# A graph layer in one core: one placement product per streamed unit with two PSUM banks, and the second aggregation in 64-row TensorE tiles

### Which function is being tuned?

```python
edge_index = jnp.stack([src, dst])
x = _layernorm(x + _L0_gnn_ref(x, edge_index, edge_attr_128, ...))   # mean of edge_attr per dst, then an MLP
x = _layernorm(x + _L1_gnn_ref(x, edge_index, ...))                  # sum of x[src] per dst, then an MLP
# L0
e_sum = jax.ops.segment_sum(edge_attr, col, num_segments=N_NODES)
cnt = jax.ops.segment_sum(ones, col, num_segments=N_NODES)
out = jnp.concatenate([x, e_sum / jnp.maximum(cnt, 1.0)[:, None], u[batch]], axis=1)
return jax.nn.relu(out @ W1 + b1) @ W2 + b2
# L1
agg = jax.ops.segment_sum(x[src], dst, num_segments=n)
h = (1.0 + eps) * x + agg
h = jax.nn.relu(_bn(h @ W1 + b1, g1, beta1, m1, v1))
return _bn(h @ W2 + b2, g2, beta2, m2, v2) + x
```

### What does the change do?

In the stream, the window sums and the counts (now an extra column, one product per edge column with a vector of ones) go into one of two PSUM banks in turn. The transpose and the four count products are replaced by two products with a constant 0/1 matrix `place` (128 x 70), which turn the sums and put each of the four windows at its offset; one add of 2 x 70 columns then replaces four adds of 2 x 32. The first layer's hidden products use two PSUM banks and not four. In the second aggregation every product contracts over 64 partitions: a build product of 98 columns becomes two of 49, one for the lower and one for the upper 64 rows, into different banks; a sum product of 256 columns becomes four of 128. The high one-hot has half the elements. The fp16 high and low halves of `x` are both scaled by 4096 and summed in one accumulator; VectorE adds the lower rows' part to `x` from PSUM, ScalarE copies the upper rows' part and GpSimd adds it. The low half of `x` is made in one VectorE operation and no longer by GpSimd and ScalarE. The core of the diff:

```diff
-NHOT = 4
+NHOT = 3
...
+XSCALE = 4096.0
...
-        hid_ps = [psB[0][:, 0, :], psB[0][:, 1, :], psB[1][:, 0, :], psB[1][:, 1, :]]
-        seg_ps = psC[0][:, 0:D]
-        turn_ps = psC[1][:, 0:2 * P]
+        wide_ps = [psB[0][:, 0, :], psB[0][:, 1, :], psB[1][:, 0, :], psB[1][:, 1, :]]
+        hid_ps = wide_ps[0:2]
+        seg_ps = [psB[1][:, i, 0:D + 1] for i in range(2)]
+        turn_ps = [psC[0], psC[1]]
...
         def tile_hi(dve, t, tb):
             nc.vector.tensor_tensor(
                 out=hi_hot[:, tb, :, :, :],
-                in0=tile_of(slot, t)[:, PAIRS:SLOTW].rearrange("p (g n) -> p g n", n=2).unsqueeze(2).to_broadcast(
-                    [P, PAIRS, TILES, 2]),
-                in1=hi_iota[:, :, :].unsqueeze(1).to_broadcast([P, PAIRS, TILES, 2]),
+                in0=tile_of(slot, t)[:, PAIRS:SLOTW].rearrange("p (g q) -> p g q", q=Q).unsqueeze(2).to_broadcast(
+                    [P, PAIRS // Q, TILES, Q]),
+                in1=hi_iota[:, :, :].unsqueeze(1).to_broadcast([P, PAIRS // Q, TILES, Q]),
                 op=ALU.is_equal).then_inc(hi_ready, 1)
...
                 pe.wait_ge(evacuated, 8 * t + g + 1)
                 for k in range(GP):
                     pair = g * GP + k
-                    last = nc.tensor.matmul(
-                        psB[g % 2][:, k // 4, (k % 4) * P:(k % 4) * P + 2 * TILES], lo_hot[:, tb, pair // Q, :, pair % Q],
-                        hi_hot[:, tb, pair, :, :].rearrange("p h n -> p (h n)"), start=True, stop=True)
+                    for n in range(2):
+                        half = slice(n * SLOTS, (n + 1) * SLOTS)
+                        last = nc.tensor.matmul(
+                            psB[g % 2][:, n, k * TILES:(k + 1) * TILES], lo_hot[half, tb, pair // Q, :, pair % Q],
+                            hi_hot[half, tb, pair // Q, :, pair % Q], start=True, stop=True)
                 last.then_inc(built, 1)
                 if also is not None and g:
                     also(g)
...
-                    psB[g % 2][:, :, :].rearrange("p a (k c) -> p (a k) c", c=P)[:, :, 0:2 * TILES].rearrange(
-                        "p k (h n) -> p h k n", n=2),
+                    psB[g % 2][:, :, 0:GP * TILES].rearrange("p n (k h) -> p h k n", h=TILES),
                     ACT.Copy).then_inc(evacuated, 1)
...
                     pe.wait_ge(sums_ready, t - 1)
+                    pe.wait_ge(half_ready, t - 1)
             steps = range(TILES) if part is None else range((part - 1) * SUM_STEP, part * SUM_STEP)
             for h in steps:
-                last = nc.tensor.matmul(psC[2 + tb][:, 0:2 * D], counts16[:, tb, h, :],
-                                        x16[:, h, :, :].rearrange("p a f -> p (a f)"), start=(h == 0),
-                                        stop=(h == TILES - 1))
+                for a in range(2):
+                    for r in range(2):
+                        half = slice(r * SLOTS, (r + 1) * SLOTS)
+                        last = nc.tensor.matmul(psC[2 * tb + r][:, 0:D], counts16[half, tb, h, :], x16[half, h, a, :],
+                                                start=(h == 0 and a == 0), stop=(h == TILES - 1 and a == 1))
             if steps[-1] == TILES - 1:
                 last.then_inc(summed, 1)
 
         def tile_sums_act(act, t, tb):
             act.wait_ge(summed, TWO + t + 1)
             act.wait_ge(z_ready, t + 1)
-            nc.scalar.activation(sums[:, tb, 0:D], psC[2 + tb][:, 0:D], ACT.Copy)
-            nc.scalar.activation(sums[:, tb, D:2 * D], psC[2 + tb][:, D:2 * D], ACT.Copy,
-                                 scale=1.0 / LOSCALE).then_inc(sums_ready, 1)
-
-        def tile_sums_pool(pool, t, tb):
+            nc.scalar.activation(sums[:, tb, :], psC[2 * tb + 1][:, 0:D], ACT.Copy).then_inc(sums_ready, 1)
+
+        def tile_half(dve, t, tb):
+
+            dve.wait_ge(summed, TWO + t + 1)
+            nc.vector.scalar_tensor_tensor(out=tile_of(zn, t), in0=tile_of(xn, t), scalar=one_eps[:, :],
+                                           in1=psC[2 * tb][:, 0:D], op0=ALU.mult, op1=ALU.add).then_inc(half_ready, 1)
+
+        def tile_z(pool, t, tb):
+            pool.wait_ge(half_ready, t + 1)
             pool.wait_ge(sums_ready, t + 1)
-            nc.gpsimd.tensor_tensor(out=sums[:, tb, 0:D], in0=sums[:, tb, 0:D], in1=sums[:, tb, D:2 * D],
-                                    op=ALU.add).then_inc(sums_added, 1)
-
-        def tile_z(dve, t, tb):
-
-            dve.wait_ge(sums_added, t + 1)
-            nc.vector.scalar_tensor_tensor(out=tile_of(zn, t), in0=tile_of(xn, t), scalar=one_eps[:, :],
-                                           in1=sums[:, tb, 0:D], op0=ALU.mult, op1=ALU.add).then_inc(z_ready, 1)
...
+            def low_part(s, b):
+                dve.wait_ge(s["hi_copied"], b + 1)
+                nc.vector.scalar_tensor_tensor(
+                    out=x16[:, b * BT:(b + 1) * BT, 1, :], in0=block_of(xn, b), scalar=XSCALE,
+                    in1=x16[:, b * BT:(b + 1) * BT, 0, :], op0=ALU.mult, op1=ALU.subtract).then_inc(s["split_done"], 1)
...
             def expand(u):
                 act.wait_ge(hot16_ready, u + 1)
                 if u >= 2:
                     act.wait_ge(seg_mm, u - 1)
-                nc.scalar.activation(
-                    onehot[:, u % 2, :, :, :].rearrange("p h (e q) w -> p (h e) q w", q=2),
-                    hot16[:, u % NHOT, :, :, :].rearrange("p e w q -> p e q w"), ACT.Copy).then_inc(onehot_ready, 1)
+                nc.scalar.activation(onehot[:, u % 2, :, :, :], hot16[:, u % NHOT, :, :, :].rearrange("p h w j -> p h j w"),
+                                     ACT.Copy).then_inc(onehot_ready, 1)
 
             def copy_unit(u):
                 act.wait_ge(seg_mm, u + 1)
                 if u >= 2:
                     act.wait_ge(seg_turned, u - 1)
-                nc.scalar.activation(seg[:, u % 2, :], seg_ps, ACT.Copy).then_inc(seg_copied, 1)
+                nc.scalar.activation(seg[:, u % 2, :], seg_ps[u % 2], ACT.Copy).then_inc(seg_copied, 1)
...
             def hot(u):
                 if u >= NHOT:
-                    dve.wait_ge(seg_turned, u - NHOT + 1)
+                    dve.wait_ge(seg_mm, u - NHOT + 1)
                 if u == UNITS - 1:
                     dve.wait_ge(tail_masked, 1)
                 nc.vector.tensor_tensor(
                     out=hot16[:, u % NHOT, :, :, :],
-                    in0=rel16[:, u * UG * EPP:(u + 1) * UG * EPP].rearrange("p (e q) -> p e q", q=2).unsqueeze(
-                        2).to_broadcast([P, UG * EPP // 2, WIN, 2]),
-                    in1=win16[:, :, :].unsqueeze(1).to_broadcast([P, UG * EPP // 2, WIN, 2]), op=ALU.is_equal
+                    in0=rel16[:, u * UG * EPP:(u + 1) * UG * EPP].rearrange("p (h j) -> p h j", j=EPP).unsqueeze(
+                        2).to_broadcast([P, UG, WIN, EPP]),
+                    in1=win16[:, :, :].unsqueeze(1).to_broadcast([P, UG, WIN, EPP]), op=ALU.is_equal
                 ).then_inc(hot16_ready, 1)
 
             def add(u):
                 base = dve.value_load(first_i[0:1, u:u + 1], min_val=0, max_val=N - 1)
                 dve.wait_ge(seg_turned, u + 1)
-                for h in range(UG):
-                    if u or h:
-                        dve.wait_ge(group_added, u * UG + h)
-                    span = acc[:, 0:2, bass.ds(base + OFFSETS[h], WIN)]
-                    nc.vector.tensor_tensor(
-                        out=span, in0=span,
-                        in1=turn_ps.rearrange("p (a c) -> p a c", a=2)[:, :, h * WIN:(h + 1) * WIN], op=ALU.add
-                    ).then_inc(group_added, 1)
+                if u:
+                    dve.wait_ge(group_added, u)
+                span = acc[:, 0:2, bass.ds(base, SPAN)]
+                nc.vector.tensor_tensor(
+                    out=span, in0=span, in1=turn_ps[u % 2][:, 0:2 * SPAN].rearrange("p (a c) -> p a c", a=2), op=ALU.add
+                ).then_inc(group_added, 1)
...
+                    if is_tile(t - 2):
+                        tile_half(dve, t - 2, tb)
+                    if is_tile(t + 1):
                         tile_hi(dve, t + 1, 1 - tb)
-                    if is_tile(t - 2):
-                        tile_z(dve, t - 2, tb)
...
+            step(nc.vector.memset(place[:, :], 0.0))
+            for h in range(UG):
+                rows_h = slice(h * WIN, (h + 1) * WIN)
+                last = nc.vector.tensor_copy(place[rows_h, OFFSETS[h]:OFFSETS[h] + WIN], ident[rows_h, rows_h])
+            last.then_inc(place_made, 1)
...
             def products(u):
                 pe.wait_ge(edges_in[u % RING], (u // RING) * 16 + (16 if u < UNITS - 1 else 16 * (UG - 1)))
                 pe.wait_ge(onehot_ready, u + 1)
-                if u:
-                    pe.wait_ge(seg_copied, u)
+                if u >= 2:
+                    pe.wait_ge(seg_copied, u - 1)
                 for j in range(EPP):
                     for h in range(UG):
```

(128 more changed lines are left out.)

47 lines of the change are left out of this document (15 added, 32 removed).

### What does the profiler show before the change?

The page is one execution under the profiler, slowest core; times in us unless marked ns, Lnnn a source line. Parts: engine busy times, 40 slices in busy tenths (PEclk is TensorE's granted clock), DMA queues, the critical chain, the costliest instruction groups (busy, mean ns, idle before and its releaser), DMA issues.

```text
span 892.4 us, 25061 instructions
## 1 busy us (share of the span) xinstructions
PE 741.1 (83%) x10078; PEld 619.2 (69%) x10078; DVE 661.1 (74%) x1100; ACT 505.1 (57%) x883; POOL 277.7 (31%) x146
## 2 busy tenths in 40 slices
PE   1865877878687877763999999999999999999872
PEld 1554555566555565542899999999999999998652
DVE  5475464645546364638899999999999999997187
ACT  2322434443443435334878878878878878878431
POOL 5210303113030403061234434334344344343221
PEclk9868998979799999965999999999999999999996
DMA  9987999988889789200000000000000000000022
GB/s 295 329 302 252 387 319 317 323 280 314 313 311 341 284 318 311 94 10 2 1 2 0 0 0 0 0 0 0 0 0 0 0 0 0 0 0 1 1 62 82
DMA packets 65673, 117.20 MB, mean 131 GB/s; under 512 B 3891, under 2 KB 11149, under 8 KB 65585
## 3 DMA queue, kind: packets, MB, share of 16 engines
q1 hardware_dynamic: 64033, 114.63, 36.9%
q0 software_dynamic: 1568, 1.61, 0.6%
HBM read 113.03 MB, written 4.03 MB: 131 GB/s over the span
## 4 chain that ended last, share of the span: by engine, by line
PE 62%; DVE 14%; issue 11%; ACT 5%; POOL 3%; DMA 2%; DVEq 2%; SPq 0%; POOLq 0%; ACTq 0%
PE psC L344 29%; PE psB L317 16%; PE psC L1217 8%; DVE acc L886 4%; POOL sources L561 3%; PE psC L1226 2%; DVE hot L872 2%; ACT xn L683 2%; PE psB L1274 1%; PE psB L1276 1%; DVE zn L1185 1%; DVE stats L1175 1%; DVE zn L846 1%; DVEq L886 1%; PE psC L1231 1%
## 5 line engine op out<-in xcount | busy, mean ns | idle before, releaser
L328 ACT ACTIVATE acc<-psB 128x784 f16<-128x784 f32 x392 | 315.0, 823 | 78.3 <-PE psB L317 77.5
L344 PE MATMUL psC<-acc 128*128 128x256 f16 x2401 | 322.5, 273 | 0.0
L359 POOL TENSOR_TENSOR sources<-sources 128x128 f32<-128x128 f32 x49 | 164.7, 3361 | 256.0 <-ACT sources L354 256.0
L344 PEld LDWEIGHTS psC<-acc 128*128 128x128 f16 x2401 | 217.8, 98 | 23.5
L294 DVE TENSOR_TENSOR ring<-zn,lo_iota 128x8192 bf16<-128x8192 bf16 x49 | 216.8, 4425 | 9.5 <-PE psB L317 6.1
L317 PE MATMUL psB<-index,ring 128*128 128x98 bf16 x3136 | 199.5, 208 | 9.9 <-ACT acc L328 7.6
L886 DVE TENSOR_TENSOR acc<-acc,psC 128x64 f32 x404 | 89.4, 221 | 157.3 <-PE psC L1231 107.2
L317 PEld LDWEIGHTS psB<-index,ring 128*128 128x128 bf16 x3136 | 176.8, 98 | 23.9 <-ACT acc L328 10.6
L1217 PE MATMUL psC<-ring,onehot 128*32 128x128 f32 x3232 | 130.8, 311 | 66.9 <-ACT seg L643 63.1
L302 DVE TENSOR_TENSOR index<-zn,hi_iota 128x6272 bf16<-128x6272 bf16 x49 | 181.1, 3696 | 5.9 <-PE psB L1276 5.9
L635 ACT ACTIVATE onehot<-hot 128x512 f32<-128x512 bf16 x101 | 63.4, 629 | 197.6 <-DVE hot L872 197.6
(11 more groups left out here) (160 smaller groups left out, 572.8 us busy)
## 6 DMA issues: line engine op xcount, KB each, us to landing
ring<-in_edge_attr SPq DMA_DIRECT2D x100, 1024.0 KB, 6.9
out_rows<-zn SPq DMA_DIRECT2D x6, 448.0 KB
src_pad<-in_src SPq DMA_DIRECT2D x1, 805.5 KB
sources<-src_pad,start_i POOLq DMA_INDIRECT x49, 4.5
zn<-in_dst SPq DMA_DIRECT2D x1, 768.0 KB
ring<-in_edge_attr SPq DMA_DIRECT2D x1, 512.0 KB
ring<-in_edge_attr SPq DMA_DIRECT2D x2, 256.0 KB
w1a_s<-in_L_gnn_W SPq DMA_DIRECT2D x1, 384.0 KB, 5.4
```

The source lines that it names most:

```text
L328: nc.scalar.activation(counts16[:, tb, :, 2 * GP * g:2 * GP * (g + 1)].rearrange("p h (k n) -> p h k n", n=2), psB[g % 2][:, :, :].rearran ...
L344: last = nc.tensor.matmul(psC[2 + tb][:, 0:2 * D], counts16[:, tb, h, :], x16[:, h, :, :].rearrange("p a f -> p (a f)"), start=(h == 0), s ...
L359: nc.gpsimd.tensor_tensor(out=sums[:, tb, 0:D], in0=sums[:, tb, 0:D], in1=sums[:, tb, D:2 * D], op=ALU.add).then_inc(sums_added, 1)
```

### What were the times without the change?

| | |
|---|---|
| median of 3 runs | 891.3 us (890.28 to 892.55) |
| profiled execution | 894.15 us, span 892.4 us |
| TensorE matmul busy | 741.1 us (83%), 10078 instructions |
| TensorE weight load busy | 619.2 us (69%), overlaps the matmuls |
| VectorE busy | 661.1 us (74%) |
| ScalarE busy | 505.1 us (57%) |
| GpSimd busy | 277.7 us (31%) |
| mean granted TensorE clock | 0.922 of full speed |
| bytes moved by DMA | 117.20 MB, mostly in the first 380 us |

### What happened to the run time?

Run time went up by 6.2%.

The kernel after takes 947.51 us (median of 4 runs, 944.98 to 948.68); the kernel before, run beside it, 891.92 us. The ratio is 1.0619, 95% interval 1.0588 to 1.065: slower by 6%. The forecast was 855 us.

What follows compares the result with a forecast made beforehand. It took TensorE, always busy in the second aggregation, as the bound there, with ScalarE the floor afterwards, and DMA at 0.90 to 0.92 in the stream. 891 - 30 (aggregation) - 6 (stream) = 855 us, range 825 to 915.

Steps and rivals of the forecast that it cites:

- the danger case: Second aggregation: 324 products each pay load and issue in series, 10.2 us per tile, ending near 975 us; slower: 0.28.
- The pace of the 64-row products: Second aggregation: a node tile would take about 7.75 us, where it took 8.38 us before.
- the forecast's own terms: Second aggregation: sums of 5.23 us plus build products of 2.6 to 3.2 us, 7.8 to 8.4 us per tile.
- The build products: Second aggregation, TensorE: 128 per tile at 20 to 25 ns each, 2.6 to 3.2 us.
- The sums: Second aggregation, TensorE: unchanged at 5.23 us per tile if row halves run side by side, 98 pairs of 128 columns.
- the new floor: Second aggregation, ScalarE: eight evacuations of 823 ns, one copy and small gaps, about 7.2 us per tile.
- The saving of the part by itself: Second aggregation: at about 7.75 us per tile, 30 us saved in all.
- The stream: Stream at DMA share 0.90 to 0.92: the shorter chain returns only part of the idle tenth of 345 us, 6 us.

Runs made afterwards that it cites:

- the stream part alone: Kernel after with its second aggregation back in 128-row products and waits added for borrowed banks; 862.72 us, ratio 0.967 to the kernel before.

### Why was the prediction wrong?

**The main cause.** The change turned 113 products per node tile into 324. The aggregation loop holds four tiles, so its TensorE code grew from 904 products and weight loads to 2,592, and no longer stayed loaded: in the aggregation the instruction queue moved 2.33 MB and not 0.13 MB. TensorE stopped 3.3 to 3.9 us at each of the ten jumps back, 36 us in all, and 0.2 to 1.4 us every 4 us or so in between, which came to some 62 us; and it ran several us at 1.2 GHz after the long stops. With the loop unrolled two tiles deep instead of four, and not one operation of a tile changed, the kernel took 816.79 us and not 947.51, or 0.917 of the kernel before. From the first to the last sum product it is 383.0 us instead of 513.8: of these 130.8 us, 94 are TensorE's idle time (98.8 us against 5.1), and the other 37 are busy time, 415.2 us against 378.1 for the same products; the mean clock of 0.94 against 1.00 accounts for most of them (6% of 514 us is 31 us, an estimate). The same happened without any of the change: the kernel before with its loop eight tiles deep, 1,808 products and weight loads, took 906.72 us against 892.41 us, with a stop of 2.5 to 2.7 us at each of its four jumps back.

The Trainium skill, page "Runtime: NRT & Kernel Launch", section "Instruction fetch mechanics", gives TensorE an instruction memory of 128 KiB, refilled in 16 KiB blocks, and says that a taken branch whose target is not in the current window of two blocks forces a fetch. The traces agree with the blocks and the 128 KiB: packets of 16 KB; loop turns of 0.19 MB (this kernel) and 0.14 MB (0.84 MB over the length of 6 turns, the kernel before with its loop eight tiles deep) were fetched anew, while half of 0.19 MB was not. They do not agree with two blocks: a loop of some 0.10 MB is about six blocks, and it ran without a fetch. The page also calls the crossing of a block in straight code mostly hidden; at some 85 products and loads per us it was not, at 27 per us it was.

**The failing step: a slower end only by the products' own price.** The prediction had one way to a slower kernel: 324 products per tile in series at 31 to 34 ns each with their loads, 10.2 us per tile and 975 us in all; a slower kernel had a chance of 0.28. The real kernel took 10.7 us per tile (42.8 us per turn of four) and 947.51 us, so the danger case came close in size, but that is luck: unhindered, with the loop two tiles deep, a tile took 7.57 us, 23 ns per product. The step that failed is a term put at nothing without a reason: fetching the loop's code. Nothing in the sum asked whether a loop with nearly three times the instructions still stays loaded. The term measured some 131 us. The profile before could have raised the question: it lists an instruction queue, and in its aggregation that queue was all but silent.

**The pace of the 64-row products: right, with terms off both ways.** Forecast were 7.75 us per tile, a little below the 7.8 to 8.4 us that the forecast's own terms gave; with the short loop it is 7.57 us. The build products were put at 20 to 25 ns and took 13 ns, a pair of row halves 26 ns, where one product of 98 columns had taken 45 ns. The Trainium skill, page "TensorE: Matmul & The Clock Gate", section "Back-to-back issue gap", states a floor of about 25 ns for up to 64 columns; the measured 13 ns per product lies below it, and 26 ns per pair fits a floor that holds per row half and not for the engine. The sums were put at their columns alone, 26.7 ns a product, and took 29 ns; before, a product of 256 columns took 111 ns, and the four that replace it take 117 ns. All of the gain is in the build. ScalarE was named the new floor at 7.2 us; it is busy 87% of the time and TensorE 100%, so TensorE still sets the pace. The saving of the part by itself was forecast as 30 us and measured as 28.3 us (411.3 to 383.0 us from first to last sum product).

**The stream: right way, a seventh of the size.** The prediction counted 6 us, arguing that the DMA share of 0.90 to 0.92 left little. The aggregation began 44.4 us earlier, and 39 us of that were won by the time of the last unit's products. In the kernel before, TensorE's waits from 27 to 370 us have this line (what it waited for: us, times, longest):

```profile
PE psC L1217 <- ACT seg L643: 63.1, 50, 3.9
```

That is TensorE waiting in 50 of the 101 units for the single bank of sums to be copied out. In the kernel after this line is gone, the DMA share goes to 1.00 to 1.02 and the rate from 318 GB/s to 350 and 361 GB/s, so the idle tenth was wholly recoverable, over the whole stream. With the stream part alone the kernel took 862.72 us against 892.41 us, 29.7 us less, with an added wait of 9.9 us of my own in it. With the loop two tiles deep the whole change saves 75.6 us, where 36 us were forecast.

**What stays open.** The stop at the end of a loop turn is 3.3 to 3.9 us in one kernel and 2.5 to 2.7 us in the other; how much of it is one block's latency and how much the wait for several blocks was not taken apart. The share of the single add, of the placement product and of the double bank in the stream's gain was not measured apart either.

### What carries over to other kernels?

Where a change multiplies instructions inside a loop, count the loop's code, not only the work: here loop code of some 0.10 MB ran without fetches, 0.14 MB cost 4 us per turn, and 0.19 MB of short products cost 131 us in all. The sign is idle time by "issue" in the midst of a run of products together with traffic on the instruction queue; the remedy was to unroll less. And a stream at a DMA share of 0.9, with TensorE waiting on a single bank, gave back that whole tenth here; which of the three changes to its chain did it was not taken apart.

### What did the runs show of the hardware that was not expected?

Products over 64 partitions, on the two halves in turn and into different banks, came closer together than the forecast had them: 13 ns per product of 49 columns and 29 ns per product of 128 columns, weight loads included, in the chain at full clock. At the pace of the 256-column products of before (111 ns), 128 columns would take 56 ns, so two halves ran side by side. A stop of 2.5 us at a loop turn was followed by 3.9 us at a granted clock of 0.56, a stop of 3.8 us by 6.1 us at 0.51, while no such fall followed the shorter stops that were looked at: after one of 1.40 us, the longest of them, at 551.81 us, the granted clock of the next 3.19 us was 1.00, and from 440 to 474 us, with seven shorter stops, it was 1.00 too. Fetching instructions in straight code also holds TensorE up when its instructions are short. The timeline of the kernel after behind its loop, in code that runs once:

```profile
859.84 0.88 PE L352 MATMUL psC<-acc 64*128 64x128 f16 x24 [1.00 <-issue]
863.85 1.00 PE L352 MATMUL psC<-acc 64*128 64x128 f16 x28 [0.85 <-issue]
867.87 0.23 PE L322 MATMUL psB<-index,ring 64*128 64x49 bf16 x4 [0.80 <-issue]
```

Every 4.0 us it stands for 0.8 to 1.0 us, without any jump back.
